# Cross-attention of a decoder kernel: scores moved to the head of a round, query transposes behind the long product, projections in two banks

## The chip, the cores and the metric

One core of one Trainium2 chip runs the whole program. The time is the device time of one execution in microseconds (us), median of three runs.

## The reference

Two post-norm decoder layers over `x` (2 x 256 rows of 512). The change lies in the cross-attention of the second layer (`_L1_xattn_ref`), which reads 512 context rows per batch item: 32 query heads of 128, 8 key/value heads, so 4 query heads share one key/value head.

```python
q = (hidden_states @ q_proj_w.T).reshape(B, Q, 32, 128)
k = (cross_attention_states @ k_proj_w.T)      # 8 heads
v = (cross_attention_states @ v_proj_w.T)      # 8 heads
q = rmsnorm(q, q_norm_w)
k = rmsnorm(k, k_norm_w)
scores = einsum('bhqd,bhkd->bhqk', q, k) * scale + attention_mask
out = einsum('bhqk,bhkd->bqhd', softmax(scores), v)
return out.reshape(B, Q, 32 * 128) @ o_proj_w.T
...
x = _layernorm(x + _L1_xattn_ref(x, ...))
```

Everything before it (first layer, self-attention, keys and values of the context) and behind it (the feed-forward part with experts) is the same in both kernels.

## The kernel before

The kernel is written per engine: each engine has one instruction stream with an order written out by hand, and counting semaphores join them. fp32 products are made of three matmuls (`product`, L1735: high x low, low x high, high x high), so every operand has a high and a low part; ScalarE (ACT) writes high parts, and VectorE (DVE) or GpSimd (POOL) subtracts to get low parts.

**Groups and rounds.** Cross-attention runs over G = 8 groups, one for each key/value head, and each group over 8 rounds u = 0..7. A *unit* u of a group is one batch item (u // 4) and one query head (u % 4): 256 query rows as two tiles q = 0, 1 of 128, against 512 keys. The loops are `pe_group` (L2114), `act_group` (L1035), `dve_group` (L1602), `pool_group` (L670) and `sp_group` (L450); groups 1 to 6 run in a hardware loop or share its body. A unit goes through the engines in this way:

- TensorE (PE), `unit_scores` (L2058): six matmuls into banks 0 to 3 (two banks for each unit, odd and even units alternating).
- DVE, `scores_max` (L1545, traced at L1553): mask, negation and row minimum from the bank into `px`, one instruction for each q.
- ACT, `scores_exp` (L989, traced at L993): exponential with row sum.
- DVE, `row_scales` (L1556; two tiny instructions, L1559 and L1561), then ACT, `rows_high` (L996, traced at L1002), then DVE, `rows_low` (L1563, traced at L1567; reads `px` and `p16`, both in SBUF). These give the two fp16 halves of the probabilities.
- the DMA queue of SyncE (SP), `transpose_parts` (L439): transposes them into `pt16`.
- PE, `unit_output` (L2070): twelve matmuls into bank 4; ACT `output_high` (L1004) and DVE `output_low` (L1570) take it from there. `unit_output(u)` waits for `output_low(u-1)`.

These stages are staggered: round u of DVE holds row_scales(u+1), output_low(u-1), rows_low(u+1) and scores_max(u+2), in this order; round u of ACT holds output_high(u-1), rows_high(u+1) and scores_exp(u+2).

**The work of the next group.** Beside this, rounds 2 to 5 compute the queries of the next group, one row tile n = 0..3 in each:

- PE `query_chunk` (L2032; twelve matmuls, all into bank 5, released by ACT's copy, `q_raw`), then
- ACT `query_raw` (L966, traced at L971: copy to `yb`) and `query_squared` (L973, at L977: square into `sqj`),
- DVE `query_sum` (L1525, at L1528 and L1530: row sums of squares),
- POOL `query_power` (L652, at L654: power -1/2 of 128x4),
- DVE `query_rows` (L1532, at L1535: multiplies `yb` by it, both in SBUF),
- PE `transpose_queries` (L2047, at L2055: four transposes into bank 6),
- ACT `query_high` (L983, at L986), DVE `query_low` (L1538, at L1542).

Before, tile n = u-2 is multiplied and squared in round u; its sum, power and rows follow in DVE round n+3; its transposes stand **first** in PE round n+4, its `query_high` in ACT ahead of the exponentials of round n+4. In DVE the order behind scores_max is query_sum, query_low, query_rows.

**The output projection.** `project` (L2083; twelve matmuls for each row tile t, t = 0..3) runs in rounds 6 and 7 of its own group and in rounds 0 and 1 of the next, always into bank 7, and waits each time that DVE's `add_projection` (L1576, at L1578) of the one before is done. DVE adds t = 2 in round 0, t = 3 in round 1, t = 0 in round 6 and t = 1 in round 7. The last two projections of the last group use banks 5 and 6.

**Weights of the next group.** ACT rounds high parts (`wo_high_half` L948 in rounds 3 and 4, `keys_high` and `wq_high_parts` (L943, at L855) in round 7 and others) and POOL subtracts (`wo_low` L632, at L635; `wq_low` L623, at L626; `keys_low` at L640; `values_low` at L645 and L650). POOL's order in a group: wq_low, values_low(1), keys_low(0), power 0, power 1, wo_low(0,1), power 2, wo_low(2,3), power 3, values_low(next, 0), keys_low(next, 1). POOL's order before the first group is power 0, power 1, values_low(0,0), power 2, power 3, values_low(0,1), and values_low(0,0) waits for ACT's values_high(0,0), which stands behind the first exponentials.

Of the kernel before, what the change touches and what calls it, by code (L numbers as in the profile page):

```python
# [11 lines left out]
ALU = mybir.AluOpType  # L12
# [31 lines left out]
def decoder_kernel(nc, x, ctx, ctxT, amask, w0T, m0T, qs, wfT, fbias, centT, asg,  # L44
                   waT, ba, wpT, bp, wqT, wkT, wvT, woT, nw, wbT, bb, raT, br, lb, const, out):
    with ExitStack() as st:
# [314 lines left out]
        SPARE = 5  # L361
# [125 lines left out]
        def _(pool):  # L487
# [178 lines left out]
            query_power(2, 0)  # L666
            query_power(3, 1)
            values_low(0, 1)
# [44 lines left out]
        def _(act):  # L713
# [307 lines left out]
            query_raw(1, 1)  # L1021
            xt_high_parts(4 * T + 3)
            query_squared(1, 1)
            query_square(2, 0)
            query_high(0, 0)
            query_high(1, 1)
            scores_exp(0, 0)
            query_square(3, 1)
            values_high(0, 0)
            rows_high(0, 0)  # L1030
            query_high(2, 2)
            scores_exp(0, 1)
            values_high(0, 1)

            def act_group(g, more, most):  # L1035
                first = isinstance(g, int) and g == 0
                for u in range(8):
# [10 lines left out]
                    if more and u >= 4:  # L1048
                        query_high(g * T + T + u - 4, u - 4)
# [4 lines left out]
                    if more and 2 <= u < 6:  # L1054
                        query_square(g * T + T + u - 2, u % 2)
                    if first and u == 0:
                        wq_high_parts(1)
# [39 lines left out]
        def _(dve):  # L1097
# [478 lines left out]
            def add_projection(n, t, at_bank=7):  # L1576
                dve.wait_ge(o_done, n + 1)
                dve.tensor_tensor(xr[:, t, :], xr[:, t, :], bank[at_bank][:], ALU.add).then_inc(o_added, 1)  # L1578

            query_sum(0, 0)  # L1580
            query_rows(0, 0)
            xt_low_parts(4 * T + 3)
            query_sum(1, 1)
# [6 lines left out]
            query_sum(3, 1)  # L1590
            row_scales(0, 0)
            query_rows(3, 1)
            rows_low(0, 0)
            scores_max(0, 1)
            query_low(2, 2)

# [5 lines left out]
            def dve_group(g, more):  # L1602
                first = isinstance(g, int) and g == 0
                for u in range(8):
# [14 lines left out]
                    elif more:  # L1619
                        scores_max(g + 1, u - 6)  # L1620
                    if first and u == 0:
                        query_low(3, 3)
                    if more and 3 <= u < 7:
                        query_sum(g * T + T + u - 3, (u - 3) % 2)
                    if more and u >= 4:
                        query_low(g * T + T + u - 4, u - 4)
                    if more and 3 <= u < 7:
                        query_rows(g * T + T + u - 3, (u - 3) % 2)
                    if u < 2 and not first:
                        add_projection(g * T - 2 + u, 2 + u)  # L1630
                    if u == 6:
                        add_projection(g * T, 0)
                    if u == 7 and more:
                        add_projection(g * T + 1, 1)
                    if not more and u == 7:
# [11 lines left out]
            add_projection(T * (G - 1) + 2, 2, SPARE)  # L1647
# [606 lines left out]
```

## Time and profile before

| what | us |
|---|---|
| median of 3 runs | 820.83 |
| lowest and highest run | 818.36, 822.95 |
| the profiled execution, device time | 822.93 |
| its span, first to last instruction | 821.1 |
| mean granted TensorE clock | 0.94 of 2.4 GHz |
| busy: PE matmul / PE weight load / DVE | 680.9 / 515.7 / 607.2 |
| busy: ACT / POOL | 500.4 / 352.9 |
| scores_max of unit 0, group 0, starts at | 322.77 |
| last rows_low of cross-attention starts near | 777 |

So cross-attention takes some 455 of the 821 us. How to read the rows further down: times are us from the start of the span; an engine's row has its start, its length, the line of the kernel, the operation, output <- input and shapes, and in square brackets how long the engine stood idle before it and what ended that. "x2" means that two equal instructions stand in one row. One round is best measured from the start of one `scores_max` pair to the next.

### The profile page before, as it was taken

To read this page: it belongs to the slowest core of one execution; us is meant where nothing else is said; L and a number is where in the kernel's file an instruction comes from. 1 tells how busy PE (TensorE), PEld (TensorE's weight loads), DVE (VectorE), ACT (ScalarE), POOL (GpSimd) and SP (SyncE) were. 2 spreads that over 40 slices of the span, in tenths; PEclk is the share of its full clock that TensorE was granted. 3 is DMA by queue.
4 is the path that set the end of the run, shared out by engine and by line. 5 is a ranking of instruction groups with operands and counts; after the bars stand their busy time and mean duration, and the time that the engine had idled before them with its cause. 6 is when DMAs were issued, how large, how long until landed. Compare 5 with 4: busy or idle time off the path is not lost.

```text
span 821.1 us, 13426 instructions
## 1 busy us (share of the span) xinstructions
PE 680.9 (83%) x3680; PEld 515.7 (63%) x3680; DVE 607.2 (74%) x1416; ACT 500.4 (61%) x995; POOL 352.9 (43%) x338
## 2 busy tenths in 40 slices
PE   5798969888888687487977978888888879778795
PEld 3355857666666475366766756667667667666574
DVE  4868667778787565768778788787787788787665
ACT  2843358788887534576676675666766766756610
POOL 0155985555555342424524435335145245240523
PEclk9879999999999689799999999989999999999899
DMA  8620214444445601364455454635544644555421
GB/s 315 239 103 22 106 21 90 91 90 90 89 90 117 121 26 36 81 141 103 78 129 129 89 116 102 145 60 128 128 79 112 141 102 79 125 129 132 86 53 51
DMA packets 208210, 85.47 MB, mean 104 GB/s; under 512 B 188144, under 2 KB 192752, under 8 KB 208176
## 3 DMA queue, kind: packets, MB, share of 16 engines
q1 hardware_dynamic: 208176, 85.07, 44.6%
q8 instruction: 15, 0.25, 0.1%
q14 instruction: 19, 0.16, 0.1%
HBM read 37.86 MB, written 1.05 MB: 47 GB/s over the span
## 4 chain that ended last, share of the span: by engine, by line
issue 29%; DVE 17%; PE 16%; ACT 14%; POOL 13%; DMA 9%; SPq 1%; DVEq 1%; ACTq 1%; POOLq 0%
DMA ptb<-phl 7%; POOL wol L635 4%; DVE p L1567 4%; PE bank L1737 4%; PE bank L1739 3%; PE bank L1738 3%; POOL small L654 3%; ACT px L993 2%; ACT p L1002 2%; DVE px L1553 2%; PE bank L1760 2%; DVE phl L1382 1%; POOL wkl L526 1%; DVE yb L1535 1%; ACT wqh L855 1%
## 5 line engine op out<-in xcount | busy, mean ns | idle before, releaser
L993 ACT ACTIVATE px<-px,small 128x512 f32<-128x512 f32 x128 | 91.5, 716 | 102.0 <-DVE small L1553 101.8
L1567 DVE SCALAR_TENSOR_TENSOR p<-px,small,p 128x512 f16<-128x512 f32 x128 | 108.5, 888 | 15.5 <-ACT p L1002 10.4
L1002 ACT ACTIVATE p<-px,small 128x512 f16<-128x512 f32 x128 | 85.0, 712 | 43.4 <-DVE small L1561 43.2
L654 POOL TENSOR_TENSOR small<-small,half 128x4 f32<-128x4 f32 x32 | 32.2, 1007 | 174.9 <-DVE small L1530 174.9
L1553 DVE CUSTOM_DVE_ANT_0 px<-bank,mk 128x512 f32<-128x512 f32 x128 | 83.1, 683 | 2.1 <-PE bank L1739 2.1
L2055 PE MATMUL bank<-cst,yb 128*128 128x128 f32 x128 | 24.2, 319 | 59.9 <-DVE yb L1535 54.2
L1535 DVE TENSOR_TENSOR yb<-yb,small 128x512 f32<-128x512 f32 x32 | 44.4, 1388 | 26.9 <-POOL small L654 26.9
L1737 PE MATMUL bank<-kl,qth 128*128 128x512 f32 x128 | 61.5, 480 | 0.8 <-DVE qtl L1542 0.8
L2055 PEld LDWEIGHTS bank<-cst,yb 128*128 128x128 f32 x128 | 15.3, 155 | 69.1 <-DVE yb L1535 63.0
L1737 PE MATMUL bank<-wol,oth 128*128 128x512 f32 x128 | 53.0, 414 | 6.9 <-DVE otl L1572 4.7
L1572 DVE SCALAR_TENSOR_TENSOR otl<-bank,small,oth 128x256 fp32r<-128x256 f32 x64 | 30.6, 478 | 37.6 <-ACT oth L1006 37.6
L1421 DVE CUSTOM_DVE_ANT_0 rowp<-bank,bias 128x128 f32<-128x128 f32 (+1 forms) x128 | 40.6, 354 | 23.9 <-PE bank L1923 21.7
L863 ACT ACTIVATE rowp<-rowp,nrm 128x128 f32<-128x128 f32 (+1 forms) x128 | 51.9, 450 | 9.0 <-DVE nrm L1421 8.6
L1739 PE MATMUL bank<-kh,qth 128*128 128x512 f32 x128 | 56.0, 437 | 0.0
L1738 PE MATMUL bank<-kh,qtl 128*128 128x512 f32 x128 | 55.7, 435 | 0.0
L1737 PE MATMUL bank<-wql,xth 128*128 128x512 f32 x128 | 52.8, 412 | 3.0 <-ACT yb L971 1.9
L635 POOL TENSOR_TENSOR wol<-woraw,woh 128x512 fp32r<-128x512 f32 x32 | 46.3, 1468 | 20.2 <-ACT woh L951 20.2
L1382 DVE SCALAR_TENSOR_TENSOR phl<-rowp,phl 128x384 f16<-128x384 f32 x64 | 42.6, 665 | 12.0 <-ACT phl L870 11.5
L1738 PE MATMUL bank<-woh,otl 128*128 128x512 f32 x128 | 51.4, 402 | 0.0
L1739 PE MATMUL bank<-woh,oth 128*128 128x512 f32 x128 | 51.1, 399 | 0.0
L1738 PE MATMUL bank<-wqh,xtl 128*128 128x512 f32 x128 | 51.0, 399 | 0.0
L1739 PE MATMUL bank<-wqh,xth 128*128 128x512 f32 x128 | 50.9, 398 | 0.0
(261 smaller groups left out, 2100.7 us busy)
## 6 DMA issues: line engine op xcount, KB each, us to landing
wqraw<-in_wqT SPq DMA_DIRECT2D x8, 1024.0 KB, 5.5
woraw<-in_woT SPq DMA_DIRECT2D x8, 1024.0 KB, 5.6
waraw<-in_waT SPq DMA_DIRECT2D x1, 3072.0 KB, 15.5
ctxn<-in_ctx SPq DMA_DIRECT2D x2, 1024.0 KB, 13.3
ctr<-in_ctxT SPq DMA_DIRECT2D x8, 256.0 KB, 2.9
wkraw<-in_wkT SPq DMA_DIRECT2D x1, 2048.0 KB, 7.7
wvraw<-in_wvT SPq DMA_DIRECT2D x1, 2048.0 KB, 7.8
m<-in_m0T SPq DMA_DIRECT2D x2, 512.0 KB, 3.8
```

The lines of the kernel that those rows point to most:

```text
L635: pool.tensor_tensor(wol[:, j, :], woraw[:, j, :], woh[:, j, :].bitcast(F32), ALU.subtract)\
L654: pool.tensor_tensor(qpw[:, 4 * slot:4 * slot + 4], qss[:, 4 * slot:4 * slot + 4], half[:, 0:4], ALU.pow)\
L863: act.activation(r, r, ACT.Exp, scale=-1.0, bias=nrm[:, 2 * (u % 2) + q:2 * (u % 2) + q + 1])\
L993: act.activation(px[k][:], px[k][:], ACT.Exp, scale=-1.0, bias=xmx[:, k:k + 1], accum_out=xz[:, k:k + 1]).then_inc(s_exp, 1)
L1002: act.activation(p16[u % 2][:, q, 0, :], px[k][:], ACT.Copy, scale=xzi[:, k:k + 1]).then_inc(r_high, 1)
L1382: dve.scalar_tensor_tensor(phl[:, u % 2, 1, :], r, PSCALE, phl[:, u % 2, 0, :], ALU.mult, ALU.subtract).then_inc(phl_ready, 1)
L1535: dve.tensor_tensor(y, y, qpw[:, 4 * slot:4 * slot + 4].unsqueeze(2).broadcast_to([P, J, HD]), ALU.mult)\
L1553: dve.tensor_tensor_reduce(px[k][:], bank[k][:], mk[:, q, :], -1.0, 3e38, ALU.add, ALU.min, xmx[:, k:k + 1]).then_inc(s_max, 1)
L1567: dve.scalar_tensor_tensor(p16[u % 2][:, q, 1, :], px[k][:], xzi[:, k:k + 1], p16[u % 2][:, q, 0, :], ALU.mult, ALU.subtract).then_inc(r_l ...
L1737: pe.matmul(into, lh, rl, start=first, stop=False)
L1738: pe.matmul(into, ll, rh, start=False, stop=False)
L1739: return pe.matmul(into, lh, rh, start=False, stop=last)
```

## The change

It changes orders, two banks and the waits that follow from them; each engine does the same arithmetic.

- **PE.** The head of a round is now `unit_scores`, then the long product (`query_chunk` or `project`), then `transpose_queries`, then `unit_output`; in round 6 the scores of the next group's unit 0 stand behind the transposes. `project` of t = 2 stands behind `unit_output(0)`. Each half of the scores waits for its own query tile only.
- **Banks.** `project` writes banks 7, 5, 5, 7 for t = 0..3 (7, 5, 5, 6 in the last group); bank 5 is shared with `query_chunk`, with waits to match.
- **ACT.** `query_high` stands behind the exponentials and behind `query_square`.
- **DVE.** `query_sum(n)` moves from round n+3 to the end of round n+2, the round in which ACT makes the square; `query_rows(n)` stands directly behind scores_max in round n+3, and `query_low` behind it. Both late additions (t = 2, 3) stand in round 1.
- **Before the first group.** ACT's values_high(0,0) and values_high(0,1) move ahead of the first exponentials; POOL's values_low(0,1) moves ahead of power 3; query_sum(3) and query_rows(3) move behind scores_max(0,1).

```diff
@@ banks
-        SPARE = 5
+        OUT_BANK = (7, 5, 5, 7)
+        LAST_BANK = (7, 5, 5, 6)
@@ POOL, before the first group
             query_power(2, 0)
+            values_low(0, 1)
             query_power(3, 1)
-            values_low(0, 1)
@@ ACT, before the first group
             query_raw(1, 1)
+            query_squared(1, 1)
             xt_high_parts(4 * T + 3)
-            query_squared(1, 1)
+            values_high(0, 0)
             query_square(2, 0)
             query_high(0, 0)
+            values_high(0, 1)
             query_high(1, 1)
             scores_exp(0, 0)
+            rows_high(0, 0)
             query_square(3, 1)
-            values_high(0, 0)
-            rows_high(0, 0)
+            scores_exp(0, 1)
             query_high(2, 2)
-            scores_exp(0, 1)
-            values_high(0, 1)
@@ act_group
-                    if more and u >= 4:
-                        query_high(g * T + T + u - 4, u - 4)
                     if u < 6:
                         scores_exp(g, u + 2)
                     elif more:
                         scores_exp(g + 1, u - 6)
                     if more and 2 <= u < 6:
                         query_square(g * T + T + u - 2, u % 2)
+                    if more and u >= 4:
+                        query_high(g * T + T + u - 4, u - 4)
@@ DVE, before the first group
             query_rows(0, 0)
+            query_sum(1, 1)
             xt_low_parts(4 * T + 3)
-            query_sum(1, 1)
...
             query_rows(2, 0)
-            query_sum(3, 1)
             row_scales(0, 0)
-            query_rows(3, 1)
             rows_low(0, 0)
             scores_max(0, 1)
+            query_sum(3, 1)
             query_low(2, 2)
+            query_rows(3, 1)
@@ dve_group
+                    if more and 3 <= u < 7:
+                        query_rows(g * T + T + u - 3, (u - 3) % 2)
+                    if u == 1 and not first:
+                        add_projection(g * T - 2, 2)
                     if first and u == 0:
                         query_low(3, 3)
-                    if more and 3 <= u < 7:
-                        query_sum(g * T + T + u - 3, (u - 3) % 2)
                     if more and u >= 4:
                         query_low(g * T + T + u - 4, u - 4)
-                    if more and 3 <= u < 7:
-                        query_rows(g * T + T + u - 3, (u - 3) % 2)
-                    if u < 2 and not first:
-                        add_projection(g * T - 2 + u, 2 + u)
+                    if u == 1 and not first:
+                        add_projection(g * T - 1, 3)
                     if u == 6:
                         add_projection(g * T, 0)
                     if u == 7 and more:
                         add_projection(g * T + 1, 1)
+                    if more and 2 <= u < 6:
+                        query_sum(g * T + T + u - 2, u % 2)
@@ PE: query_chunk, unit_scores, project
+                    if t == 0 and not (isinstance(g, int) and g <= 1):
+                        pe.wait_ge(o_added, n - T - 1)
...
-                pe.wait_ge(q_low, g * T + 2 * b + 2)
                 for q in range(2):
+                    pe.wait_ge(q_low, g * T + 2 * b + q + 1)
...
-                if to != 7:
-                    pe.wait_ge(s_max, 16 * G)
+                if t == 1 and not last:
+                    pe.wait_ge(q_raw, g * T + 2 * T)
+                elif t == 3:
+                    pe.wait_ge(o_added, n - 2)
                 elif not (isinstance(n, int) and n == 0):
                     pe.wait_ge(o_added, n)
+                to = bank[LAST_BANK[t] if last else OUT_BANK[t]]
@@ pe_group
-                    if more and u >= 4:
-                        transpose_queries(g * T + T + u - 4, u % 2)
                     if u < 6:
                         unit_scores(g, u + 2)
-                    elif more:
-                        unit_scores(g + 1, u - 6)
-                    if u < 2 and not first:
-                        project(g * T - 2 + u, 2 + u, g - 1)
+                    if more and u == 7:
+                        unit_scores(g + 1, 1)
+                    if u == 1 and not first:
+                        project(g * T - 1, 3, g - 1)
                     if more and 2 <= u < 6:
                         query_chunk(g * T + T + u - 2, u - 2, range(C), g + 1)
                     if u >= 6:
                         project(g * T + u - 6, u - 6, g)
+                    if more and u >= 4:
+                        transpose_queries(g * T + T + u - 4, u % 2)
+                    if more and u == 6:
+                        unit_scores(g + 1, 0)
+                    if first and u == 0:
+                        transpose_queries(3, 1)
                     unit_output(g, u)
+                    if u == 0 and not first:
+                        project(g * T - 2, 2, g - 1)
```

Before the first group PE's transposes of tiles 0 and 1 also move a few matmuls forward, and that of tile 3 moves into round 0 of group 0.

## Rows read from the trace of the kernel before

**Rows 1.** The page, part 1: busy us (share of the span) x instructions
```profile
PE 680.9 (83%) x3680; PEld 515.7 (63%) x3680; DVE 607.2 (74%) x1416; ACT 500.4 (61%) x995; POOL 352.9 (43%) x338
```

**Rows 2.** Waits, 330 to 722 us: who waited for whom, total us, times, longest
```profile
PE bank L2055 <- DVE yb L1535: 48.6, 25, 3.8
...
DVE px L1553 <- PE bank L1739: 0.9, 3, 0.4
```

**Rows 3.** Windows, one row per round, rounds 0 to 7 of one group: length, busy us
```profile
571.57:576.81 5.24, 5.24 (x31) 4.22 (x29) 4.09 (x12) 3.72 (x8) 3.38 (x3) 1.00 0.53 99
576.81:582.19 5.38, 5.38 (x32) 4.26 (x29) 4.33 (x11) 3.63 (x8) 1.30 (x1) 1.00 0.52 97
582.19:588.00 5.81, 5.81 (x33) 4.43 (x33) 3.45 (x11) 4.22 (x9) 0.00 (x0) 1.00 0.84 167
588.00:594.67 6.67, 4.06 (x22) 3.29 (x20) 4.82 (x13) 5.65 (x11) 1.01 (x1) 0.82 0.69 169
594.67:603.56 8.89, 8.55 (x43) 6.61 (x43) 7.54 (x14) 5.99 (x11) 3.94 (x3) 0.94 0.31 59
603.56:612.00 8.44, 6.06 (x30) 4.63 (x29) 7.44 (x14) 4.81 (x10) 3.92 (x3) 0.84 0.33 62
612.00:620.22 8.22, 7.70 (x41) 6.02 (x40) 7.13 (x15) 4.43 (x9) 3.51 (x3) 0.95 0.76 191
620.22:629.09 8.87, 7.30 (x40) 5.43 (x39) 6.43 (x12) 5.52 (x10) 5.92 (x5) 1.00 0.31 59
```

**Rows 4.** Timeline of DVE, round 5 of that group
```profile
604.78 0.68 DVE L1528 TENSOR_REDUCE small<-sqj 128x4 f32<-128x512 f32 x1
605.50 0.17 DVE L1530 TENSOR_SCALAR small<-small 128x4 f32<-128x4 f32 x1
...
606.79 1.75 DVE L1535 TENSOR_TENSOR yb<-yb,small 128x512 f32<-128x512 f32 x1 [0.53 <-POOL small L654]
608.46 1.24 DVE L1559 TENSOR_SCALAR small<-small 128x2 f32<-128x2 f32 x1
609.73 0.17 DVE L1561 RECIPROCAL small<-small 128x2 f32<-128x2 f32 x1
...
610.69 1.41 DVE L1567 SCALAR_TENSOR_TENSOR p<-px,small,p 128x512 f16<-128x512 f32 x2 [0.41 <-ACT p L1002]
```

**Rows 5.** Timeline of ACT, round 2 (first two) and round 4
```profile
584.34 0.57 ACT L971 ACTIVATE yb<-bank 128x512 f32<-128x512 f32 x1
585.03 0.63 ACT L977 ACTIVATE sqj<-yb 128x512 f32<-128x512 f32 x1
...
593.82 0.58 ACT L986 ACTIVATE qth<-bank 128x512 fp32r<-128x512 f32 x1
```

**Rows 6.** Timeline of POOL, rounds 7 and 5
```profile
566.89 5.89 POOL L626 TENSOR_TENSOR wql<-wqraw,wqh 128x512 fp32r<-128x512 f32 x4
...
605.75 1.01 POOL L654 TENSOR_TENSOR small<-small,half 128x4 f32<-128x4 f32 x1 [4.62 <-DVE small L1530]
606.73 2.94 POOL L635 TENSOR_TENSOR wol<-woraw,woh 128x512 fp32r<-128x512 f32 x2
```

**Rows 7.** Timeline of DVE, rows_low pairs beside POOL's work
```profile
568.36 3.29 DVE L1567 SCALAR_TENSOR_TENSOR p<-px,small,p 128x512 f16<-128x512 f32 x2
...
776.54 1.55 DVE L1567 SCALAR_TENSOR_TENSOR p<-px,small,p 128x512 f16<-128x512 f32 x2
```

**Rows 8.** Timeline of POOL at the second of those pairs
```profile
777.71 1.51 POOL L695 TENSOR_TENSOR wbl<-wbraw,wbh 128x512 fp32r<-128x512 f32 x1 [0.84 <-ACT wbh L1072]
```

**Rows 9.** Timeline of DVE before and in the first round of group 0
```profile
322.77 0.69 DVE L1553 CUSTOM_DVE_ANT_0 px<-bank,mk 128x512 f32<-128x512 f32 x1 [1.27 <-PE bank L1739]
...
329.08 0.69 DVE L1535 TENSOR_TENSOR yb<-yb,small 128x512 f32<-128x512 f32 x1 [4.91 <-POOL small L654]
...
339.76 0.68 DVE L1553 CUSTOM_DVE_ANT_0 px<-bank,mk 128x512 f32<-128x512 f32 x1
```

**Rows 10.** Timeline of POOL there
```profile
326.93 1.15 POOL L650 TENSOR_TENSOR vl<-vsc,vh 128x512 f16<-128x512 f32 x1 [8.76 <-ACT vh L963]
```

More of the change, by code:

```diff
@@ L1574, in output_low, with add_projection @@
                     .then_inc(a_low, 1)
-            def add_projection(n, t, at_bank=7):
+            def add_projection(n, t):
                 dve.wait_ge(o_done, n + 1)
-                dve.tensor_tensor(xr[:, t, :], xr[:, t, :], bank[at_bank][:], ALU.add).then_inc(o_added, 1)
+                rows = bank[LAST_BANK[t] if isinstance(n, int) and n >= T * (G - 1) else OUT_BANK[t]]
+                dve.tensor_tensor(xr[:, t, :], xr[:, t, :], rows[:], ALU.add).then_inc(o_added, 1)
             query_sum(0, 0)
             query_rows(0, 0)
+            query_sum(1, 1)
             xt_low_parts(4 * T + 3)
-            query_sum(1, 1)
             query_rows(1, 1)
@@ L2081, in unit_output, with project @@
                 ins.then_inc(a_done, 1)
-            def project(n, t, g, to=7):
+            def project(n, t, g):
+                last = isinstance(g, int) and g == G - 1
                 pe.wait_ge(wo_split, g * J + J)
                 pe.wait_ge(a_low, g * 8 + 4 * (t // 2) + 4)
-                if to != 7:
-                    pe.wait_ge(s_max, 16 * G)
+                if t == 1 and not last:
+                    pe.wait_ge(q_raw, g * T + 2 * T)
+                elif t == 3:
+                    pe.wait_ge(o_added, n - 2)
                 elif not (isinstance(n, int) and n == 0):
                     pe.wait_ge(o_added, n)
+                to = bank[LAST_BANK[t] if last else OUT_BANK[t]]
                 cols = slice(t % 2 * P, (t % 2 + 1) * P)
                 for j in range(J):
-                    ins = product(bank[to][:], oth[:, t // 2, j, cols], otl[:, t // 2, j, cols], woh[:, j], wol[:, j],
+                    ins = product(to[:], oth[:, t // 2, j, cols], otl[:, t // 2, j, cols], woh[:, j], wol[:, j],
                                   j == 0, j == J - 1)
@@ L2101, in _ @@
             pe.wait_ge(xt_ready, 4 * T + 3)
-            query_chunk(2, 2, (0, 1, 2), 0)
+            query_chunk(2, 2, (0, 1), 0)
             transpose_queries(0, 0)
-            query_chunk(2, 2, (3,), 0)
+            query_chunk(2, 2, (2, 3), 0)
             transpose_queries(1, 1)
@@ L2111, in _ @@
             transpose_queries(2, 0)
-            transpose_queries(3, 1)
             def pe_group(g, more):
@@ L2134, in _ @@
             pe_group(G - 1, False)
-            project(T * (G - 1) + 2, 2, G - 1, SPARE)
+            project(T * (G - 1) + 2, 2, G - 1)
             pe.wait_ge(a_low, 8 * G)
@@ L2138, in _ @@
             transpose_ln(5, 1, 4)
-            project(T * (G - 1) + 3, 3, G - 1, SPARE + 1)
+            project(T * (G - 1) + 3, 3, G - 1)
             def experts_in(t):
```

4 lines of the change are left out of this document (2 added, 2 removed).

## The prediction

> **What bounds the kernel now.** I read the page's busy shares first. TensorE has the largest [rows 1], and the waits of cross-attention name its largest gap: 48.6 us in 25 waits in which the query transposes wait for `query_rows` on DVE, while DVE waits for PE's scores only 0.9 us in all [rows 2]. So the two are not even: PE waits for DVE, DVE hardly ever for PE. Which of them sets a round is seen in the windows by round [rows 3], each from one `scores_max` to the next. Rounds 0 to 2 take 5.2 to 5.8 us, round 3 takes 6.7, rounds 4 to 7 take 8.2 to 8.9; the group takes 57.52 us.
>
> I call the start of a `scores_max` pair T and follow what DVE and ACT must do to the next one. The pair leaves DVE at T+1.22 (603.56, next instruction 604.78 [rows 3, 4]). ACT's two exponentials end at T+2.15 (582.19, next instruction 584.34 [rows 3, 5]). With no other work row_scales starts about then, and rows_high, rows_low and the next T follow at fixed distances: reciprocal to rows_low 0.96 (609.73, 610.69), the rows_low pair 1.31 (612.00) [rows 3, 4]. Such a loop is about 4.8 us, and what stands in it is added to it. Round 2 has ACT's copy and square between (0.69 to its start, then 0.63 long, about 0.54 to the next instruction [rows 5]): 5.81. Round 5 has on DVE query_sum 0.72 + 0.08, query_low 0.6 (taken as half a scores_max pair, the same size), a wait for POOL's power, query_rows 1.75 and row_scales 1.24 in one line [rows 4]: 8.44. The round is this DVE-ACT line, without PE in it. PE needs about 5.5 us for a round's matmuls and 6.1 with transposes (rounds 0 and 1 show it continuously busy over 5.24 and 5.38 us [rows 3]).
>
> Two of the durations are lengthened: query_rows 1.75 here, 0.69 elsewhere [rows 4, 9], row_scales 1.24 for two elements, 0.17 as its neighbour reciprocal. Both lie beside POOL's wo_low, 606.73 to 609.67 [rows 6]. And a rows_low pair takes 3.29 beside wq_low, 1.41 alone [rows 4, 6, 7]. A DVE instruction with both inputs in SBUF, or the tiny scale, ends only after POOL's current one does. The Trainium skill, "SBUF — State Buffer", section "Who interferes with whom", has this as a port pair locked for a whole instruction; the trace agrees (3.29 against 1.41).
>
> **The change, round by round.** The moves put things into the line as well as out of it. POOL works 2.94 us on wo_low twice in a group either way; the question is what it stands beside.
>
> *Round 2.* query_sum(0) now ends the round, and waits for ACT's square: T+2.15 + 0.69 + 0.63 = 3.47, sum from 3.5, its scaling step at 4.21, row_scales at 4.29. Then + 0.20 (reciprocal) + 0.96 to 1.04 (rows_low) + 1.31: next T at 6.82, before 5.81. **+1.0.**
>
> *Round 3.* query_rows(0) at T+1.22 is free: power 0 was made long before, and ACT is on its exponentials. query_sum(1) waits for the square (T+3.4), scaling step A = T+4.13. Undisturbed, the next T is A+2.6 = 6.7 as now (6.67). But POOL starts power 1 at A+0.25 and wo_low at A+1.23 (605.50, 605.75, 606.73 [rows 4, 6]), and rows_low starts at A + 0.08 + 0.20 + 0.96 to 1.04 = A+1.24 to 1.32. The pair falls on the two wo_low instructions. Cost: by the pair beside wq_low 3.29 - 1.41 = 1.9; worked through, the first waits 1.3 and runs 0.55, the second again: 2.05. Next T at T+8.8, before 6.67. **+2.1.**
>
> *Round 4.* query_rows(1) is free. query_low(0) now waits for query_high(0), behind exponentials, copy and square: 2.15 + 0.6 + 0.54 = 3.3, + 0.58 [rows 5] = 3.9; low 0.6; sum 0.7: A = 5.20, undisturbed T+7.8. Before, 8.89 with the lengthened rows and scales (1.06 + 1.07). wo_low(2,3) now falls on rows_low, + 2.05: T+9.86. **+1.0.**
>
> *Round 5.* The same to A = 5.20; behind power 3 stands values_low's first half, one instruction of at most its second half's 1.15 [rows 10], which holds the first rows_low only: + 0.8. T+8.6, before 8.44. **+0.2.**
>
> *Round 6.* No square: query_high(2) done at 2.75, low 3.36, the addition 3.96, row_scales there, held by values_low's second half (1.15, from about T+3.45) to 4.65: T+6.98, before 8.22. **-1.2.**
>
> *Round 7.* query_high(3) stood in the shadow of rows_low and now stands between exponentials and wq_high, on ACT's side, which ends last there: 0.58 less the overlap [rows 5], **+0.5** (8.87 to 9.4). wq_low lies on rows_low as before.
>
> *Rounds 0 and 1.* ACT ends last in both. The addition moved to round 1 (0.6) takes time in which DVE waits for the exponentials: row_scales at T+2.4 instead of 2.3, covered. Without that cover it would cost 0.6. **0.**
>
> Sum: +3.54 in a group with round 7, +3.0 without. Seven groups prepare a next one, six with wq_high: 7 x 3.0 + 6 x 0.5 = **+24**.
>
> *PE.* Its transposes no longer wait long, but it now waits for output_low and bank 5. Followed from round to round, its scores are done at least 1.5 us before DVE asks for them. Two banks for the projections, new waits, the two halves of the scores: priced at nothing, covered by that margin; if it goes, each costs at most a `project`, 2.8 us. The SP queue keeps its order, and its loads (weights of 1 MB) are asked for by events that come no later within a round; nothing is queued behind them but transposes of later units. The Trainium skill, "Perfetto Trace Analysis", section "Optimizing Tensor Performance", wants independent products to rotate through PSUM banks; by it this part alone would win something, by my rows it wins only on PE, where it is not counted.
>
> *Before the first group.* The 4.91 us in which DVE waits for power 2 go [rows 9]: POOL was held by values_low(0,0), which waited 8.76 us for ACT [rows 10], and ACT's values_high now comes first. Scores, query_rows(3) and the first max come about 1 us earlier as well. From 322.77 to 339.76 [rows 9] are 17 us; I get 12, and a start 1 us earlier: **-6** (between -4.9, the wait alone, and -7.5).
>
> **Total: +18** on the profiled execution's 822.93 gives 841. That execution lies 2.1 above the median of 820.83, so against the median: **839**.
>
> **The unknown: who gets the port.** rows_low comes 0.01 to 0.09 us behind wo_low. I take POOL as first, by the same order at query_rows (606.73 against 606.79). If DVE comes first, the first instruction runs free and only the second waits: by 776.54, where POOL started within the pair and the pair took 1.55 [rows 7, 8], down to nearly nothing; with POOL holding back and then holding the second, about 1.15. Bounds of the cost per pair: 0.1 and 2.05, 14 pairs.
>
> **Rivals.**
> 1. *DVE gets the port first* in most pairs at 1.15 each: 14 x 0.9 = 12.6 less, +5 to +6, **826**. For it: the margin is 0.01 in the nearer case. Against: nothing shows DVE winning a tie. The Trainium skill page named above says that who issues first wins; that is why this is a case of its own.
> 2. *wo_low does not touch rows_low* (the other side): POOL starts late enough, or DVE early enough, that rounds 3, 4, 5 cost 6.7, 7.8, 7.8. Then a group is +1.0, 0, -1.1, -0.6, -1.2, +0.5 = -1.4; over seven -10, and -6: **805**. It decides where the collision costs under 0.8 a pair. Against it: the fixed 1.22 of POOL and 1.24 of DVE.
> 3. *PE sets the round after all*: its 48.6 us [rows 2] are won: **770**. For: the busy share 83% [rows 1]. Against: DVE's 0.9 us.
> 4. *PE falls behind*, since output, project and scores now stand in a longer line with transposes waiting for query_low: 1 us in half of the rounds on top of the forecast, **850** or more.
>
> **How the numbers follow.** Forecast 0.55, rival 1 0.17, rival 2 0.13, rival 3 0.04, rival 4 0.11. What a measurement can tell from no change is about 0.5% (4 us). Rival 2 and 3 are faster: 0.17. Rival 1 lies between 822 and 830; 0.12 of it and a little of rival 2 and of the rest within 0.5%: 0.12. Slower: 0.71. The range holds the forecast with its start-up bounds (835 to 844), rival 1 and the nearer part of rivals 2 and 4: 816 to 848.
>
> **What would show it.** Right: rounds 3 and 4 near 8.8 and 9.9 with rows_low pairs of some 3.4 us under L635; round 2 at 6.8; round 6 at 7.0; DVE idle for ACT's square before L1528; query_rows at 0.69; PE's wait for yb gone though the time is longer; scores of unit 2 near 333.5. Wrong: rows_low pairs of 1.4 in rounds 3 and 4, rounds with DVE waiting for PE's scores, or rounds 4 to 6 near 6.1 us, PE's own time.

## The result and the profile after

The kernel changed takes **845.17 us** (median of 4 runs, 841.79 to 848.16), the kernel before 821.89 in the same comparison (4 runs, 818.36 to 826.64). The ratio is 1.028, with a 95% interval of 1.021 to 1.035: slower. The profiled execution took 841.79, its span 840.0, against 822.93 and 821.1 before.

Part 1 of the page hardly moved [rows 1]: the same work, spread over 19 us more.

```profile
PE 683.1 (81%) x3679; PEld 517.9 (62%) x3680; DVE 606.1 (72%) x1416; ACT 500.9 (60%) x995; POOL 350.8 (42%) x338
```

The waits from 325 to 735 us (who waited for whom, total us, times, longest) show the waits that the change was aimed at gone, and others in their place. PE's 48.6 us for `yb` [rows 2] have shrunk to 4.2. But DVE now waits 40.5 us for `query_high` and 25.9 for ACT's square, and PE waits for output_low and for the bank that ACT copies:

```profile
DVE qtl L1543 <- ACT qth L987: 40.5, 26, 2.0
PE bank L1741 <- DVE otl L1573: 32.8, 8, 5.0
...
DVE small L1529 <- ACT sqj L978: 25.9, 14, 2.2
PE bank L1741 <- ACT yb L972: 19.9, 9, 2.6
...
PE bank L2061 <- DVE yb L1536: 4.2, 1, 4.2
```

The windows of rounds 0 to 7 of the same group as [rows 3] (columns as there: length, then the busy us of PE, PEld, DVE, ACT and POOL, granted clock, DMA share, GB/s):

```profile
575.34:580.59 5.25, 5.25 (x23) 4.25 (x23) 3.50 (x11) 3.72 (x8) 3.41 (x3) 0.94 0.53 99
580.59:585.97 5.38, 5.38 (x31) 4.34 (x30) 4.64 (x13) 3.74 (x8) 1.29 (x1) 1.00 0.52 97
585.97:592.83 6.86, 6.86 (x37) 5.34 (x36) 4.10 (x13) 4.33 (x9) 1.01 (x1) 1.00 0.87 196
592.83:601.64 8.81, 8.81 (x54) 7.03 (x52) 6.91 (x13) 5.20 (x10) 3.95 (x3) 1.00 0.41 90
601.64:611.49 9.85, 5.41 (x31) 4.13 (x31) 7.29 (x14) 5.76 (x11) 3.91 (x3) 1.00 0.28 53
611.49:620.11 8.62, 6.50 (x28) 4.55 (x27) 6.14 (x15) 4.82 (x10) 2.02 (x2) 0.82 0.30 57
620.11:627.19 7.08, 7.08 (x44) 6.01 (x43) 5.70 (x13) 4.31 (x9) 1.17 (x1) 0.98 0.85 214
627.19:636.49 9.30, 4.44 (x20) 3.07 (x19) 7.07 (x13) 6.00 (x11) 5.87 (x5) 0.68 0.32 63
```

Rounds 2, 3 and 4 are longer by 1.05, 2.14 and 0.96, rounds 5 and 7 by 0.18 and 0.43, round 6 shorter by 1.14. PE counts as busy over the whole of round 3, where it was busy for 4.06 of 6.67 us before. The windows are cut at DVE's instructions, so matmuls of neighbouring rounds fall into this one (54 for 22; over the eight windows they are 268 for 272). A reader of busy shares would call PE the bound there; x7 below has the same PE order in that round and takes 6.71.

How round 4 (from 601.64) is made is seen on DVE. `query_rows` is free (0.68 where it was 1.75 [rows 4]); `query_low` waits 2.00 for `query_high`; the sum, its scaling step and row_scales follow, and then the rows_low pair takes 3.40 where it took 1.41:

```profile
602.86 0.68 DVE L1536 TENSOR_TENSOR yb<-yb,small 128x512 f32<-128x512 f32 x1
605.54 0.69 DVE L1543 TENSOR_TENSOR qtl<-bank,qth 128x512 fp32r<-128x512 f32 x1 [2.00 <-ACT qth L987]
606.15 0.68 DVE L1529 TENSOR_REDUCE small<-sqj 128x4 f32<-128x512 f32 x1
606.86 0.17 DVE L1531 TENSOR_SCALAR small<-small 128x4 f32<-128x4 f32 x1
...
608.17 3.40 DVE L1568 SCALAR_TENSOR_TENSOR p<-px,small,p 128x512 f16<-128x512 f32 x2 [0.49 <-ACT p L1003]
611.49 0.68 DVE L1554 CUSTOM_DVE_ANT_0 px<-bank,mk 128x512 f32<-128x512 f32 x1
```

POOL's timeline in rounds 3 and 4 shows what stands beside the pairs. DVE's pair of round 3 starts at 598.21 (second block), wo_low at 598.20; that of round 4 at 608.17, wo_low at 608.08:

```profile
598.20 2.97 POOL L636 TENSOR_TENSOR wol<-woraw,woh 128x512 fp32r<-128x512 f32 x2
607.11 1.01 POOL L655 TENSOR_TENSOR small<-small,half 128x4 f32<-128x4 f32 x1 [5.94 <-DVE small L1531]
608.08 2.94 POOL L636 TENSOR_TENSOR wol<-woraw,woh 128x512 fp32r<-128x512 f32 x2
```

```profile
598.21 3.51 DVE L1568 SCALAR_TENSOR_TENSOR p<-px,small,p 128x512 f16<-128x512 f32 x2 [0.16 <-ACT p L1003]
```

ACT's timeline has the cause of the other wait: copy, square and only then `query_high`.

```profile
603.78 0.57 ACT L972 ACTIVATE yb<-bank 128x512 f32<-128x512 f32 x1
604.39 0.63 ACT L978 ACTIVATE sqj<-yb 128x512 f32<-128x512 f32 x1
604.93 0.58 ACT L987 ACTIVATE qth<-bank 128x512 fp32r<-128x512 f32 x1
```

**The account of the two spans** (+18.9). From the first query copy before group 0 to the `scores_max` of unit 2: 30.17 us before (309.59 to 339.76), 24.06 after (304.52 to 328.58), so -6.1. Groups 0 to 6: 401.5 before, 428.3 after, +26.8. Group 7: 31.5 to 34.6, +3.0. The tail +0.2. Code ahead of all that, which is the same in both, came out 5.1 shorter in this one trace. Without that last item the sum is +23.9, and the medians differ by 23.3.

### The profile page after: what moved, and what is told of

It is laid out like the page before. It is cut to its first block, busy times and chain, and to the rows that moved or that the text cites. A ratio compares the mean times of both kernels' runs of the same rounds, so it can differ in the third digit from the quotient of the medians.

```text
span 840.0 us, 13469 instructions
## 1 busy us (share of the span) xinstructions
PE 683.1 (81%) x3679; PEld 517.9 (62%) x3680; DVE 606.1 (72%) x1416; ACT 500.9 (60%) x995; POOL 350.8 (42%) x338
## 3 DMA queue, kind: packets, MB, share of 16 engines
HBM read 37.86 MB, written 1.05 MB: 46 GB/s over the span
## 4 chain that ended last, share of the span: by engine, by line
DVE 24%; ACT 22%; PE 21%; issue 16%; DMA 10%; POOL 4%; SPq 1%; DVEq 1%; ACTq 1%; POOLq 0%
DVE p L1568 8%; DMA ptb<-phl 7%; PE bank L1741 6%; PE bank L1743 6%; PE bank L1742 6%; ACT px L994 5%; ACT p L1003 4%; DVE px L1554 3%; ACT yb L972 2%; ACT qth L987 2%; DVE small L1529 2%; ACT wqh L856 1%; DMA ctxn<-in_ctx 1%; DVE phl L1383 1%; POOL wkl L527 1%
## 5 line engine op out<-in xcount | busy, mean ns | idle before, releaser
L1568 DVE SCALAR_TENSOR_TENSOR p<-px,small,p 128x512 f16<-128x512 f32 x128 | 141.0, 1141 | 19.3 <-ACT p L1003 16.1
L1741 PE MATMUL bank<-pta,vh 128*128 128x256 f16 x128 | 41.1, 321 | 37.5 <-DVE otl L1573 37.5
L1741 PE MATMUL bank<-wol,oth 128*128 128x512 f32 x128 | 54.8, 428 | 12.2 <-POOL wol L636 9.8
L1741 PE MATMUL bank<-kl,qth 128*128 128x512 f32 x128 | 58.3, 456 | 0.4 <-DVE qtl L1543 0.4
L1422 DVE CUSTOM_DVE_ANT_0 rowp<-bank,bias 128x128 f32<-128x128 f32 (+1 forms) x128 | 40.5, 354 | 24.5 <-PE bank L1927 21.8
L636 POOL TENSOR_TENSOR wol<-woraw,woh 128x512 fp32r<-128x512 f32 x32 | 46.3, 1468 | 23.3 <-ACT woh L952 23.3
L1543 DVE TENSOR_TENSOR qtl<-bank,qth 128x512 fp32r<-128x512 f32 x32 | 22.1, 691 | 46.0 <-ACT qth L987 46.0
L1742 PE MATMUL bank<-kh,qtl 128*128 128x512 f32 x128 | 53.3, 416 | 0.0
L1743 PE MATMUL bank<-kh,qth 128*128 128x512 f32 x128 | 53.3, 416 | 0.0
L627 POOL TENSOR_TENSOR wql<-wqraw,wqh 128x512 fp32r<-128x512 f32 x32 | 46.1, 1469 | 9.6 <-ACT wqh L856 6.5
L871 ACT ACTIVATE phl<-rowp 128x384 f16<-128x384 f32 x64 | 33.5, 524 | 26.0 <-DMA ptb<-phl 22.9
```

The costliest lines, as they stand in the source:

```text
L627: pool.tensor_tensor(wql[:, c, :], wqraw[:, c, :], wqh[:, c, :].bitcast(F32), ALU.subtract)\
L636: pool.tensor_tensor(wol[:, j, :], woraw[:, j, :], woh[:, j, :].bitcast(F32), ALU.subtract)\
L1422: dve.tensor_tensor_reduce(rowp[:, u % 2, cols], bank[1 + u % 2][:, cols], bias[:, u // 2 % 2, cols], -1.0, 3e38, ALU.add, ALU.min, nrm[:, ...
L1568: dve.scalar_tensor_tensor(p16[u % 2][:, q, 1, :], px[k][:], xzi[:, k:k + 1], p16[u % 2][:, q, 0, :], ALU.mult, ALU.subtract).then_inc(r_l ...
L1741: pe.matmul(into, lh, rl, start=first, stop=False)
L1742: pe.matmul(into, ll, rh, start=False, stop=False)
```

## The experiments

Each starts from the changed kernel unless said. In the table, a round (r2 to r7) is the difference of two `scores_max` starts in the group of [rows 3], the fifth, that is group 4; "0 to 6" is the sum of these seven groups, in us.

| kernel | us | ratio, interval | r2 | r3 | r4 | r5 | r6 | r7 | 0 to 6 | group 7 |
|---|---|---|---|---|---|---|---|---|---|---|
| before | 821.89 |  | 5.80 | 6.67 | 8.89 | 8.46 | 8.21 | 8.89 | 401.5 | 31.5 |
| after | 845.17 | 1.028 (1.021, 1.035) | 6.86 | 8.81 | 9.85 | 8.62 | 7.09 | 9.29 | 428.3 | 34.6 |
| x1 | 848.15 | 1.031 (1.024, 1.038) | 5.81 | 6.67 | 8.75 | 11.94 | 8.31 | 9.30 | 430.5 | 33.4 |
| x2 | 823.27 | 1.002 (0.999, 1.005) | 6.88 | 8.81 | 8.78 | 7.54 | 5.58 | 8.81 | 402.7 | 36.4 |
| x3 | 848.25 | 1.031 (1.025, 1.038) | 5.81 | 6.68 | 8.58 | 12.38 | 8.31 | 8.82 | 429.8 | 34.7 |
| x4 | 847.98 | 1.033 (1.025, 1.040) | 6.87 | 8.80 | 9.88 | 9.08 | 7.10 | 9.31 | 432.9 | 31.3 |
| x5 | 822.00 | 0.999 (0.997, 1.002) | 5.80 | 6.67 | 8.74 | 8.62 | 8.21 | 9.29 | 405.3 | 32.7 |
| x6 | 816.84 | 0.994 (0.992, 0.997) | 5.81 | 6.68 | 9.04 | 8.45 | 8.20 | 8.88 | 401.4 | 32.3 |
| x7 | 820.13 | 0.996 (0.993, 0.999) | 6.87 | 6.71 | 7.87 | 7.78 | 8.85 | 9.33 | 403.8 | 31.1 |
| x8 | 786.46 | 0.957 (0.953, 0.961) | 6.88 | 6.71 | 7.10 | 6.91 | 5.59 | 8.86 | 369.8 | 31.9 |
| x9 | 776.29 | 0.945 (0.940, 0.949) | 6.88 | 6.72 | 7.12 | 6.92 | 5.97 | 7.01 | 358.2 | 31.7 |
| x10 | 785.35 | 0.955 (0.951, 0.960) | 6.87 | 6.71 | 7.10 | 6.93 | 5.59 | 8.89 | 368.9 | 31.6 |

The ratio is to the kernel before in the same comparison (its medians: 820.88 for x1 to x4, 822.49 for x5 to x8, 821.62 for x9 and x10).

### x1: the sum of squares back in round n+3

```diff
-                    if more and 3 <= u < 7:
-                        query_rows(g * T + T + u - 3, (u - 3) % 2)
...
+                    if more and 3 <= u < 7:
+                        query_sum(g * T + T + u - 3, (u - 3) % 2)
                     if more and u >= 4:
                         query_low(g * T + T + u - 4, u - 4)
+                    if more and 3 <= u < 7:
+                        query_rows(g * T + T + u - 3, (u - 3) % 2)
...
-                    if more and 2 <= u < 6:
-                        query_sum(g * T + T + u - 2, u % 2)
```

> The changed kernel with one part undone: DVE's query_sum(n) stands in round n+3 again, ahead of query_low and query_rows, instead of at the end of round n+2. ACT, PE, POOL and the banks stay changed. Line theory (the round is the DVE-ACT line, so a sum that waits for the square of its own round lengthens it): round 2 from 6.87 back to 5.8, round 3 from 8.8 to 6.7 (wo_low moves one round later), round 4 about 9, round 5 about 9 (a little longer, since query_rows and row_scales meet wo_low again), round 6 about 7.9: some 3 us less in each of seven groups, about 20 us in all, near 825. PE-order theory (the time went into the transposes behind the long product and the shared bank): this edit leaves PE's order alone, so no more than 5 us change.

Rounds 2, 3 and 4 came as expected, but round 5 took 11.94, and the time is 848.15: missed. PE's timeline and DVE's at that place (round 5 ends at 626.40):

```profile
620.17 0.79 PE L1741 MATMUL bank<-wol,oth 128*128 128x512 f32 x1 [5.99 <-POOL wol L636]
```

```profile
626.40 0.69 DVE L1554 CUSTOM_DVE_ANT_0 px<-bank,mk 128x512 f32<-128x512 f32 x1 [3.25 <-PE bank L1743]
```

With the sum one round later, power 2 and the wo_low behind it end later too (620.1). In the changed kernel the next group's scores stand in round 6 behind `project(0)`, which needs wo_low; so PE waits 5.99, then DVE waits 3.25 for the scores. The edit undid one part of the change and left another that had relied on it.

### x2: query_high ahead of the exponentials

```diff
+                    if more and u >= 4:
+                        query_high(g * T + T + u - 4, u - 4)
                     if u < 6:
                         scores_exp(g, u + 2)
...
-                    if more and u >= 4:
-                        query_high(g * T + T + u - 4, u - 4)
```

> The changed kernel with another part undone: ACT's query_high stands ahead of the exponentials again. Line theory: in rounds 4 and 5 query_low no longer waits until T+3.9, the sum's scaling step comes at T+4.1 instead of T+5.2, so these rounds fall from 9.85 and 8.62 to about 8.8 and 7.6; round 6 falls by about 0.5, round 7 by 0.5 (9.3 to 8.8): 2.6 us a group and 0.5 more for six, about 20 us less, near 825. PE-order theory: query_high now waits for transposes that stand behind the long product and holds the exponentials back, so the time stays or grows.

As expected: 823.27. Rounds 4 to 7 lose 1.07, 1.08, 1.51 and 0.48, and this one place is worth 22 us. Rounds 2 and 3 keep their length. Group 7 took 1.8 us more than in the changed kernel, and round 1 took 6.58, 6.58 and 6.08 in groups 4 to 6 (5.38 to 5.68 in the changed kernel), with DVE waiting 0.41 to 0.61 for a `project`; so part is given back there. The section on the prediction has the reason for group 7.

### x3: both

> Both undone: DVE's sum, low and rows and ACT's query_high in the order of the kernel before; PE's order, the banks, the two late additions in round 1 and the start-up stay changed. Line theory: group length back to 57 to 58, the start-up gain of 6 stays, the last group keeps its loss of 3: near the kernel before less 3 to 6, about 817. PE-order theory: most of the 23 us stay, about 840.

848.25, missed for the reason of x1: round 5 takes 12.4. Its edit is both of the above.

### x4: PE's transposes back at the head of the round

```diff
+                    if more and u >= 4:
+                        transpose_queries(g * T + T + u - 4, u % 2)
                     if u < 6:
                         unit_scores(g, u + 2)
...
-                    if more and u >= 4:
-                        transpose_queries(g * T + T + u - 4, u % 2)
```

> The changed kernel with PE's transpose_queries at the head of a round again (the banks and all other orders stay changed). Line theory: PE has slack, the rounds stay at 6.9, 8.8, 9.85, 8.6, 7.1, 9.3, time as the changed kernel within 0.5% (845). PE-order theory: the rounds with transposes get shorter and most of the 23 us come back, about 825.

As expected: 847.98. The waits of this kernel show PE held at the transposes again, now for the bank that query_low must empty:

```profile
PE bank L2061 <- DVE qtl L1543: 53.9, 18, 5.4
```

These waits take 53.9 us of PE's time, more than the 48.6 of before. They lengthen round 5, by 0.46 (DVE waits 0.37 to 0.38 for PE's scores at its end), and the first group by 2.1 in all, so groups 0 to 6 take 4.6 more; group 7 takes 3.3 less. So they are not quite free, but they are worth a small part of their length.

### x5: x1, with the scores at the head of round 6

```diff
-                    if more and u == 7:
-                        unit_scores(g + 1, 1)
+                    if more and u >= 6:
+                        unit_scores(g + 1, u - 6)
...
-                    if more and u == 6:
-                        unit_scores(g + 1, 0)
```

> The kernel of x1_sum_back (query_sum back in round n+3) with one edit more: in round 6 PE makes the next group's first scores at the head of the round, ahead of project(0), as before. In x1 round 5 took 12 us because these scores stood behind project(0), which waited for wo_low. Line theory: round 5 falls from 12.0 to about 8.6, the other rounds stay as in x1 (5.8, 6.7, 8.7, 8.3, 9.3): 3.3 us in seven groups, 23 us less than x1, near 825. Rival (x1's round 5 is long because the sum's own order is bad on DVE): no change against x1, 848.

822.00: as expected. Round 5 falls from 11.94 to 8.62, by one line of PE's order. This settles x1, and shows the price of the sum's place with the collision that it brings: 23 us against the changed kernel, 1.1, 2.1 and 1.1 in rounds 2, 3 and 4 of each group, with 1.1 given back in round 6.

### x6: the kernel before, with the part ahead of the first group alone

The edit is the blocks of the diff headed "before the first group" and PE's few matmuls there, such as

```diff
             query_power(2, 0)
+            values_low(0, 1)
             query_power(3, 1)
-            values_low(0, 1)
```

> The kernel before with only the part of the change ahead of the first group (ACT's values_high and POOL's values_low(0,1) earlier, sum 3 and rows 3 behind scores_max(0,1), tile 3's transposes in round 0, each half of the scores waiting for its own tile). The groups keep the old orders and lengths. Line theory: 6 us less than before, near 815. Rival (the 6 us are only what later rounds would have waited anyway): no difference.

816.84 against 822.49, near the 815 expected; groups 0 to 6 are those of before. The part ahead of the first group is a gain of 5.6 us by itself.

### x7: POOL waits before wo_low

```diff
+                    pool.wait_ge(q_norm, g * T + T + 2)
                 wo_low(g, (0, 1))
                 if more:
                     query_power(g * T + T + 2, 0)
+                    pool.wait_ge(q_norm, g * T + T + 3)
                 wo_low(g, (2, 3))
                 if more:
                     query_power(g * T + T + 3, 1)
+                    pool.wait_ge(q_norm, g * T + T + 4)
                     values_low(g + 1, 0)
```

and PE's scores at the head of round 6, as in x5. `q_norm` counts `query_rows`, which stands behind scores_max: POOL starts when the pair is over.

> The changed kernel, but POOL starts wo_low only after query_rows of rounds 4 and 5 and values_low after that of round 6, so that it runs while DVE reads banks or waits, and not beside rows_low; the scores of the next unit 0 stand at the head of round 6, so that a later wo_low does not hold them. Port theory (rows_low waits for POOL's instructions): rows_low pairs of 1.4 instead of 3.5, 3.4 and 2.25; rounds 3 to 5 at 6.8, 7.8, 7.8; 4.5 to 5 us less in each of seven groups, near 812. Rival (the pairs are long for another reason, DMA or ACT): the pairs stay long and the time at 845.

Its windows, rounds 3 to 6, and the pair of round 4 with wo_low:

```profile
586.66:593.37 6.71, 5.62 (x31) 4.34 (x30) 4.82 (x13) 5.20 (x10) 1.01 (x1) 1.00 0.54 125
593.37:601.24 7.87, 7.36 (x45) 5.85 (x43) 5.30 (x14) 5.77 (x11) 3.54 (x3) 1.00 0.36 67
601.24:609.03 7.79, 3.48 (x9) 2.48 (x8) 5.31 (x15) 4.81 (x10) 3.49 (x3) 0.75 0.36 67
609.03:617.88 8.85, 8.85 (x42) 7.25 (x41) 5.69 (x14) 4.54 (x9) 2.21 (x2) 0.83 0.70 178
```

```profile
595.44 2.53 POOL L636 TENSOR_TENSOR wol<-woraw,woh 128x512 fp32r<-128x512 f32 x2 [3.37 <-DVE yb L1539]
```

```profile
599.91 1.41 DVE L1571 SCALAR_TENSOR_TENSOR p<-px,small,p 128x512 f16<-128x512 f32 x2 [0.49 <-ACT p L1006]
```

The pair takes 1.41 and rounds 3 to 5 are 6.7, 7.9 and 7.8, the numbers that rival 2 of the prediction gave for no collision (6.7, 7.8, 7.8). So the collision is what the prediction called it. Round 6 was missed (8.85, where the changed kernel has 7.09), and with it the time: 820.13, for about 812 expected. With the scores at the head of round 6, PE stands still for 4.31 us until DVE's query_low is done:

```profile
605.97 0.79 PE L1744 MATMUL bank<-kl,qth 128*128 128x512 f32 x1 [4.31 <-DVE qtl L1546]
```

The second wo_low pair (603.23 to 605.72) is over by then, so it isn't what holds `project(0)`. PE then ran the scores and this project at the lower of its two levels (1.2 GHz): its matmuls follow each other at 0.43 us until 611.7 and at 0.23 from 612.1 on, beside a granted clock of 0.83 in the window of the round. The transposes, query_high and query_low stand behind them. Group 6 of the same run has the same order and nearly the same stop, 4.23 us, but there the matmuls are back at 0.23 after 3.0 us: from the stop's end to the transposes it takes 4.9 us for 6.3, and round 6 takes 7.31. So some 1.5 of the 1.8 us are the lower level.

### x8: x7 with x2, and in rounds 6 and 7 PE's scores, transposes, then project

```diff
                     if more and u >= 6:
                         unit_scores(g + 1, u - 6)
+                        transpose_queries(g * T + T + u - 4, u % 2)
...
                     if u >= 6:
                         project(g * T + u - 6, u - 6, g)
-                    if more and u >= 4:
+                    if more and u in (4, 5):
                         transpose_queries(g * T + T + u - 4, u % 2)
```

> A version meant to be fast: x2_high_first (ACT's query_high ahead of the exponentials) with x7's waits on POOL, and in rounds 6 and 7 PE's scores and transposes both ahead of project. Line and port theory: rounds 5.2, 5.4, 6.9, 6.8, 7.0, 7.0, 5.8, 8.8 = 53 against 57.4 before, 4.5 us in seven groups, the start-up's 6, less up to 4 lost in the last group: near 788. If PE then sets the round (it needs 6.1 us in rounds 4 to 7 at full clock, more at the lower one), DVE waits for scores and rounds 4 to 6 come out near 7.5 to 8: near 805.

786.46, with 788 expected: 58.7 us below the changed kernel. The groups have lost 58.5.

### x9: x8, and wq_low behind the pairs of rounds 0 and 1 instead of on top of round 7's and 0's

```diff
                 if more:
-                    wq_low(g + 1)
+                    pool.wait_ge(r_low, g * 16 + 4)
+                    wq_low(g + 1, (0, 1))
+                    pool.wait_ge(r_low, g * 16 + 6)
+                    wq_low(g + 1, (2, 3))
+                pool.wait_ge(r_low, g * 16 + 8)
```

> x8_combined with POOL's wq_low moved too: half of it starts at the scores_max of round 0, half at that of round 1, and values_low(1) and keys_low(0) at that of round 2, so that none of it stands beside rows_low. Port theory: the rows_low pair of round 7 falls from 3.2 to 1.4 and the round from 8.8 to about 7.0, in groups 1 to 6; round 0 of group 0 falls by 1.4; rounds 0 and 1 grow by at most 0.3: about 10 us less than x8, near 776. Rival (ACT's wq_high alone sets round 7): the pair gets short but the round stays at 8.8.

776.29, as expected: 5.5% below the kernel before, and the fastest of all. (The third wait in the diff moves the other POOL work, values_low and keys_low, to round 2.) Its windows, rounds 5 to 7 of the fifth group:

```profile
569.16:576.07 6.91, 4.92 (x21) 3.53 (x19) 5.51 (x14) 4.82 (x10) 3.52 (x3) 0.82 0.41 76
576.07:582.04 5.97, 5.97 (x34) 4.82 (x33) 5.16 (x13) 4.43 (x9) 2.21 (x2) 0.93 0.82 172
582.04:589.05 7.01, 6.21 (x41) 4.80 (x40) 4.65 (x12) 5.53 (x10) 1.30 (x1) 1.00 0.60 153
```

Round 7 is 7.0 instead of 8.9, with 1.30 of POOL in it instead of 5.9. The groups have lost 11.6 against x8, the median 10.2.

### x10: x8 with the transposes at the head in rounds 4 to 7

```diff
+                    if more and u >= 4:
+                        transpose_queries(g * T + T + u - 4, u % 2)
                     if u < 6:
                         unit_scores(g, u + 2)
                     if more and u >= 6:
                         unit_scores(g + 1, u - 6)
-                        transpose_queries(g * T + T + u - 4, u % 2)
...
-                    if more and u in (4, 5):
-                        transpose_queries(g * T + T + u - 4, u % 2)
```

> x8_combined with PE's transpose_queries at the head of rounds 4 to 7 again. The question is whether the changed PE order is worth something once the DVE-ACT line is short (rounds of 5.6 to 7.1 against PE's 6.1). Line theory: the transposes wait for query_low of the tile before, about T+2.5, and the scores behind them end near T+4.6, before the next T at T+6.7 to 7: no change in rounds 3 to 5, up to 0.5 more in round 6, so 786 to 791. PE-order theory: the rounds with transposes grow by the wait for query_rows, 1 to 2 us each, 815 or more.

785.35, next to x8's 786.46: no difference that can be told, again.

## Why the prediction was right, and where its terms were off

The forecast was its likeliest case, and the case came: slower, 845 for 839, with the causes named. By its own steps:

- **What bounds the kernel.** The line from scores_max over ACT, DVE and POOL to the next scores_max, without PE. x2 moved one instruction on ACT and won 22 us; x4 gave PE 53.9 us of waits at a price of 4.6 us in groups 0 to 6. x1 shows one limit: the line is without PE as long as PE's scores stand behind nothing that waits for the line. Group 7 below and x7's round 6 show another: after a long stop PE's next matmuls run at the lower level, and they can come into the line.
- **Rounds.** Forecast and measured: round 2 6.82 and 6.87, round 3 8.8 and 8.80, round 4 9.86 and 9.85, round 5 8.6 and 8.62, round 6 6.98 and 7.08, round 7 9.4 and 9.30; rounds 0 and 1 unchanged. Within round 4, `query_low` was put at T+3.9 and stands at 3.90, the scaling step at 5.20 and stands at 5.22.
- **The port.** In groups 0 to 6 POOL came first in all 14 wo_low pairs, by under 0.01 to 0.09 us; the rows_low pairs took 3.39 to 3.52. Such small leads say little by themselves; the lengths say more: POOL's first instruction took 1.26 to 1.28 each time, its length clear of DVE, and DVE's first one took 1.73 to 1.83 where it takes 0.75 alone. Rival 1 (826) is out. The prediction's working of the pair doesn't give its own figure: 1.3 + 0.55, twice, is 3.7, which is 2.3 over 1.41, and it entered 2.05; the measured excess is 1.98 to 2.11. x7 takes the collision away without touching DVE's order and wins what was charged for it, 2.1 in round 3 and 2.0 in round 4. The section "Who interferes with whom" of "SBUF — State Buffer" in the Trainium skill has the engine that issues first as the one that keeps the port; the trace agrees, down to a lead of 0.01 us (598.20 against 598.21).
- **Rival 2** was right on what the kernel would be without the collision, round by round (x7), and wrong on whether it takes place.
- **Rivals 3 and 4.** PE's wait was not won (x4, x10); rival 3's time should read 772, 820.8 less 48.6. PE behind the line is a real case, seen in x1; in the changed kernel DVE waits for PE only in group 7.
- **Ahead of the first group** -6 was forecast, -6.1 came; x6 has -5.6 alone. The scores_max of unit 2, forecast near 333.5, stands at 328.58: this is the forecast less the 5.1 us by which the unchanged code ahead of it came out shorter.
- **The groups.** +24 forecast, +26.8 measured. The terms were of the right size in the group that I summed against, but that group stood for seven. Its round 4 took 8.89; over the seven groups this round took 8.69 on average before and 9.86 after, +1.17 for +0.97, or 1.4 us in all. Round 6 gave back 1.12 for 1.24 (8.18 and 7.06 on average): 0.8 us. Round 1, priced at 0, took 5.68 for 5.38 in groups 5 and 6: 0.6 us. Both follow a round 7 behind whose stop PE was granted less of its clock than behind the others (0.55 from 633 to 638, 0.66 from 572 to 577); that this is the cause isn't shown.
- **Group 7** was priced at 0 and cost 3.0. This is the step of the prediction that failed: "Two banks for the projections, new waits, the two halves of the scores: priced at nothing, covered by that margin; if it goes, each costs at most a `project`, 2.8 us". What the trace shows in its place has two parts.

  *Rounds 0 and 1 took 12.9 for 10.9.* In round 7 of every group, PE stands still until output_low(7) is done, and only then starts unit_output(0) of the next group (most of the 32.8 us in 8 waits above). In group 4 it stood 4.86 us and went on at 633.26, 3.23 ahead of the next scores_max; it ran at the lower level, and round 0 kept its 5.2. Round 7 of group 6 has no wq_high and takes 7.03 for 9.29, so PE goes on only 1.59 ahead of the scores_max at 756.87. It had stood 4.11 us, and its matmuls run at the lower level, 1.2 GHz (granted clock 0.50): those of 512 columns follow each other at 0.43 us until 760.35 and at 0.23 from there. unit_output(0) and a `project` at that level are in the way of the scores; DVE waited for those 0.54 and 1.24 for the next project. PE in groups 4 and 6, then the windows around the second:

```profile
633.26 0.39 PE L1741 MATMUL bank<-pta,vh 128*128 128x256 f16 x1 [4.86 <-DVE otl L1573]
...
755.28 0.37 PE L1741 MATMUL bank<-pta,vh 128*128 128x256 f16 x1 [4.11 <-DVE otl L1573]
```

```profile
748.00:751.00 3.00, 3.00 (x23) 2.44 (x21) 2.59 (x6) 1.52 (x3) 0.00 (x0) 1.00 0.80 262
751.00:755.20 4.20, 0.17 (x1) 0.00 (x0) 2.64 (x7) 2.86 (x8) 1.94 (x2) 0.80 0.87 115
755.20:758.00 2.80, 2.72 (x13) 2.03 (x14) 2.46 (x5) 1.32 (x3) 0.33 (x1) 0.50 0.12 25
758.00:762.00 4.00, 4.00 (x14) 3.12 (x14) 2.26 (x7) 3.32 (x8) 1.17 (x1) 0.71 0.61 114
```

```profile
762.80 0.69 DVE L1554 CUSTOM_DVE_ANT_0 px<-bank,mk 128x512 f32<-128x512 f32 x1 [0.54 <-PE bank L1743]
...
766.01 0.69 DVE L1580 TENSOR_TENSOR xr<-xr,bank 128x512 f32<-128x512 f32 x1 [1.24 <-PE bank L1743]
```

  x4 and x7 have the same code in group 7, and PE goes on there at the same distance from the scores_max, 1.59 and 1.60 ahead of it, but after shorter stops:

```profile
763.54 0.27 PE L1741 MATMUL bank<-pta,vh 128*128 128x256 f16 x1 [1.37 <-DVE otl L1573]
```

```profile
737.58 0.27 PE L1744 MATMUL bank<-pta,vh 128*128 128x256 f16 x1 [1.80 <-DVE otl L1576]
```

  Both run at the full level, and rounds 0 and 1 take 10.5 together. x5 stands between: a stop of 2.62, the lower level for a part of these matmuls (granted clock 0.60 from 733.67 to 737.97), 12.2. So 2.4 of the 12.9 us go with the lower level.

  *Round 3 took 8.97 for 7.93.* ACT waits there for the load of `woraw`: 1.97 in the changed kernel (first row), 0.92 before, 1.03 in x4 (second row), where the round takes 8.03:

```profile
778.77 1.06 ACT L952 ACTIVATE woh<-woraw 128x1024 fp32r<-128x1024 f32 x1 [1.97 <-DMA woraw<-in_woT]
```

```profile
783.71 1.06 ACT L952 ACTIVATE woh<-woraw 128x1024 fp32r<-128x1024 f32 x1 [1.03 <-DMA woraw<-in_woT]
```

  In all twelve traces this round is this wait and 7.0 us more. x6, which has the group 7 of before, has 1.70 and 8.71, so the load can be late without the change; what makes it late stays open. All this is a comparison of traces; no run was made for group 7.

Two things were not tried. No run undid the two banks alone; x5 keeps them, and over the seven groups no round there is shorter on average than in x6 (same groups as before, old banks) by more than 0.01 us. And the 5.1 us by which the unchanged code ahead of cross-attention differs between the two traces is unexplained: the first `scores_max` falls between 316 and 327 us in the twelve traces, though the changed kernel and the nine kernels made from it have the same code ahead of it.

The forecast was 6.2 us below the median: 2.8 of it the groups, 3.0 group 7, and the rest rounding and a median of before that is 1.1 higher in this comparison.

## What to carry to other kernels

Before taking a wait off the engine with the largest busy share, follow the loop from one instance of a stage to the next over all engines, and price only what stands in it: here 54 us of PE's waiting cost 4.6 us, and one ACT instruction moved behind the exponentials cost 22 us. When a move changes the time at which another engine is set free, ask which port or operand that engine's work will then share with the loop, and give it a wait that puts it where the loop is idle: the same wo_low work of POOL cost 2.1 beside the rows_low pair, and nothing in rounds 3 and 4 once it stood behind scores_max (x7). And undo one part of a change only together with what leans on it (x1 against x5: 26 us from the place of six matmuls).

## What the runs showed of the hardware

The near-tie between POOL and DVE, with leads from under 0.01 to 0.09 us, went to POOL in all 14 pairs, and round 3 has the same 8.8 in x2 and x4, where the pairs meet in the same way; in one pair of each, the two starts are the same (367.77 in x2, 728.69 in x4), and there too POOL's first instruction took 1.28 and DVE's 1.83. The collision is not free for POOL either: two wo_low instructions took 2.93 to 2.98 us beside the pair and 2.49 to 2.54 clear of it (x7). After 4.11 us without a matmul PE ran 5.1 us at a granted clock of 0.50, and after 4.31 us (x7) some 6 us with a matmul every 0.43 us instead of 0.23; in both cases what DVE waited for next stood behind those matmuls. After 1.37 and 1.80 us (x4, x7, at the place of the first) it ran at the full level. An idle time that costs nothing by itself can come back in this way.
